# Gathers counted by edge steps instead of by (step, window) pairs in a two-layer graph attention kernel

### What is the reference?

```python
kj = k[src] + e                                   # e = (edge_attr @ W_edge.T) @ We.T
alpha = einsum('ehc,ehc->eh', q[dst], kj) * scale
alpha = segment_softmax(alpha, dst)
out = segment_sum((v[src] + e) * alpha[..., None], dst)
x = layernorm(x + (beta * x_r + (1 - beta) * out) @ W_m2n.T)   # beta: a sigmoid gate
```

```python
scores = sum(q[dst] * k[src], -1) * scale + edge_weight * we + be
out = segment_sum(v[src] * segment_softmax(scores, dst)[:, None], dst)
```

### What does the change do?

The gathers of a layer run over the 391 steps, once each, into a ring of 16 slots, with the source indices held in SBUF for the whole run. A pair finds the slot of its step in a table: VectorE (and in layer 1 TensorE) reads eight slots into registers at the head of each chunk and addresses the rows with them. SyncE reads five table entries for each pair and, when the step's gather has landed, raises a semaphore that VectorE waits for. GpSimd reads for eight steps at a time the number of the pair at which each step starts, and waits against those registers. The second pair of a step loads edge features that are zero, since the first has already added them to the rows; a drain orders the two adds. In layer 1 all rows are fetched, and the dot products use another VectorE instruction. The marking of indices outside of the window goes.

```diff
+SLOTS = 2 * CH
...
+        def held(ap, slot):
+
+            return ap[:, bass.ds(slot, 1), :, :].rearrange("p o j n -> p (o j) n")
+
+        def load_row(engine, ap):
+
+            return nc.values_load_multi_w_load_instructions(ap, engines=[engine])[1]
...
-                    t = sp.value_load(tw_int[0:1, 0, bass.ds(g, 1)])
-                    w = sp.value_load(tw_int[0:1, 1, bass.ds(g, 1)])
+                    t, w, te, even, odd = load_row(ENGINE.SP, pair_tab[0:1, g, 0:5])
+                    landing[g] = even, odd
...
-                        sp.dma_start(ea[place][0:DR, :], a["eaT"][:, bass.ds(t * SUPER, SUPER)])\
+                        sp.dma_start(ea[place][0:DR, :], a["eaT"][:, bass.ds(te * SUPER, SUPER)])\
...
+                def tell_landed(g):
+
+                    even, odd = landing.pop(g)
+                    sp.wait_ge(s["gathered"][0], even)
+                    sp.wait_ge(s["gathered"][1], odd)
+                    sp.sem_inc(s["landed"], 1)
...
                         if more(c, st + 2):
                             load_ahead(c, par, st)
+                        tell_landed(CH * c + st)
...
-                def emit(c, par, scores, sums):
-                    for st in range(CH if scores else 0):
-                        b, n = st % 2, CH // 2 * c + st // 2
-                        pool.wait_ge(L.idx_sem[st], L.idx_before + 16 * (c + 1))
-
-                        after(pool, s["msg" if L is L0 else "agg"], CH * (c - 2) + st + 1)
-                        after(pool, s["score"], CH * c + st - LEAD + 1)
-                        after(pool, s["gathered"][b], 64 * n)
-                        for j in range(JT):
-                            pool.indirect_dma_start(
-                                out=L.rows[par][:, st, j, 0:D], out_offset=None, in_=L.table,
-                                in_offset=bass.IndirectOffsetOnAxis(ap=idx[par][:, st, j:j + 1], axis=0),
-                                bounds_check=None if L is L0 else N - 1, oob_is_err=L is L0)\
-                                .then_inc(s["gathered"][b], 16)
-                chunks(pool, emit)
+                summed = s["msg" if L is L0 else "agg"]
+                starts = {}
+
+                for t in range(NS):
+                    if t % 8 == LEAD - 1:
+                        k = t - LEAD + 1
+                        starts.update(zip(range(k, k + 8), load_row(ENGINE.Pool, start_tab[0:1, k:k + 8])))
+                    if t >= LEAD:
+                        stand_by(pool, gate, s["score"], starts[t - LEAD + 1])
+                    if t >= SLOTS:
+                        stand_by(pool, gate, summed, starts.pop(t - SLOTS + 1))
+                    after(pool, s["gathered"][t % 2], 64 * (t // 2))
+                    for j in range(JT):
+                        pool.indirect_dma_start(
+                            out=L.rows[:, t % SLOTS, j, 0:D], out_offset=None, in_=L.table,
+                            in_offset=bass.IndirectOffsetOnAxis(ap=src_all[:, t * JT + j:t * JT + j + 1], axis=0))\
+                            .then_inc(s["gathered"][t % 2], 16)
...
+            t0, new = t_of[0:1, :], fresh[0:1, :]
+            v.tensor_copy(pair_tab[0:1, :, 0], t0)
+            v.tensor_scalar(pair_tab[0:1, :, 1], w_of[0:1, :], float(NW - 1), None, ALU.min)
+            v.memset(fresh[0:1, 0:1], 0.0)
+            v.tensor_tensor(fresh[0:1, 1:NPAIR], t_of[0:1, 1:NPAIR], t_of[0:1, 0:NPAIR - 1], ALU.is_equal)
...
+            v.tensor_tensor(pair_tab[0:1, :, 2], t0, new, ALU.add)
+            v.tensor_copy(slot_tab[0:1, :], slot_i)
...
-                    b, n = st % 2, CH // 2 * c + st // 2
-                    v.wait_ge(s["gathered"][b], 64 * (n + 1))
+                    b = st % 2
+                    v.wait_ge(s["landed"], CH * c + st + 1)
                     v.wait_ge(s["e"], CH * c + st + 1)
-                    kv = kv_rows[par][:, st, :, :].rearrange("p j (m n) -> p j m n", m=2)
+                    kv = held(kv_rows, slot[CH * c + st]).rearrange("p j (m n) -> p j m n", m=2)
                     v.tensor_tensor(kv, kv, e_ps(b).rearrange("p (j n) -> p j n", j=JT).unsqueeze(2)
                                     .to_broadcast([P, JT, 2, DM]), ALU.add).then_inc(s["added"], 1)
...
-                    g, b, n = CH * c + st, st % 2, CH // 2 * c + st // 2
-                    v.wait_ge(s["gathered"][b], 64 * (n + 1))
+                    g, b = CH * c + st, st % 2
+                    v.wait_ge(s["landed"], g + 1)
                     v.wait_ge(s["q"], g + 1)
+                    x1 = held(x1_rows, slot.pop(g))
                     for j in range(JT):
-                        i = v.tensor_tensor_reduce(
-                            out=prod[:, j, :], in0=x1_rows[par][:, st, j, 0:D], in1=q_ps(L, b)[:, j * D:(j + 1) * D],
-                            scale=1.0, scalar=0.0, op0=ALU.mult, op1=ALU.add,
-                            accum_out=score[par][:, st * JT + j, 0:1])
+                        i = v.scalar_tensor_tensor(
+                            out=prod[:, j, :], in0=x1[:, j, 0:D], scalar=1.0, in1=q_ps(L, b)[:, j * D:(j + 1) * D],
+                            op0=ALU.mult, op1=ALU.mult, accum_out=score[par][:, st * JT + j, 0:1])
                     i.then_inc(s["score"], 1)
...
-                    if L is L0:
-                        v.tensor_scalar(beyond[:, :], inside[:, :], -float(NO_NODE), float(NO_NODE), ALU.mult, ALU.add)
-                        yield
-                        own = idx[par][:, :, 0:JT]
-                        for b in range(2):
-                            v.wait_ge(s["gathered"][b], 64 * (CH // 2) * (c + 1))
-                        v.tensor_tensor(own, own, beyond[:, :].rearrange("p (s j) -> p s j", j=JT), ALU.add)\
-                         .then_inc(s_owned, 1)
...
+                        slot.update(zip(range(CH * c, CH * c + CH),
+                                        load_row(ENGINE.DVE, slot_tab[0:1, CH * c:CH * c + CH])))
...
+                            if not sums or st >= 2:
+                                v.drain()
                             add_edges(c, par, st + 1)
...
+                    summed = msg[st % OHS] if L is L0 else held(x1_rows, slot.pop(g))
                     for j in range(JT):
-                        i = mm(agg_ps(L, b), oh[:, st % OHS, j, :],
-                               msg[st % OHS][:, j, :] if L is L0 else x1_rows[par][:, st, j, :], j == 0, j == JT - 1)
+                        i = mm(agg_ps(L, b), oh[:, st % OHS, j, :], summed[:, j, :], j == 0, j == JT - 1)
                     i.then_inc(s["agg"], 1)
```

More of the change, by code:

```diff
@@ L15 @@
 from concourse import mybir
-F32, BF16, I32 = mybir.dt.float32, mybir.dt.bfloat16, mybir.dt.int32
+F32, BF16, I32, U16 = mybir.dt.float32, mybir.dt.bfloat16, mybir.dt.int32, mybir.dt.uint16
 ALU = mybir.AluOpType
 ACT = mybir.ActivationFunctionType
+ENGINE = mybir.EngineType
 AX = mybir.AxisListType
@@ L133, in build @@
         keep_tab = sb("keep_tab", [P, NPAIR])
-        tw_int = sb("tw_int", [1, 2, NPAIR], I32)
+        pair_tab = sb("pair_tab", [1, NPAIR, 8], U16)
+        slot_tab = sb("slot_tab", [1, NPAIR], U16)
+        start_tab = sb("start_tab", [1, SG * P], U16)
+        src_all = sb("src_all", [P, NS * JT], I32)
         last_pair = sb("last_pair", [P, 4])
@@ L139, in build @@
         ps = ctx.enter_context(nc.psum_tensor("ps", [P, 8, 512], F32))
-        idx = [sb(f"idx{b}", [P, CH, 4 * JT], I32) for b in range(2)]
+        idx = [sb(f"idx{b}", [P, CH, 3 * JT], I32) for b in range(2)]
         dst_row = [sb(f"dst_row{b}", [P, SUPER], I32) for b in range(PLACES)]
@@ L145, in build @@
         ea = [sb(f"ea{b}", [P, SUPER]) for b in range(PLACES)]
[L146 to L149, removed]
+        pair_no, t_of, w_of = [dst_row[b][:, 0:NPAIR].bitcast(F32) for b in range(3)]
+        row_i, slot_i, even_i = (dst_row[3][0:1, 0:NPAIR], ea[0][0:1, 0:NPAIR].bitcast(I32),
+                                 ea[1][0:1, 0:NPAIR].bitcast(I32))
+        fresh, rest = ea[2][:, 0:NPAIR], ea[3][:, 0:NPAIR]
+        ew = [i[:, :, 2 * JT:3 * JT].bitcast(F32) for i in idx]
+        rows = sb("rows", [P, SLOTS * JT * (D + 1)])
+        space = [rows[:, b * CH * JT * (D + 1):(b + 1) * CH * JT * (D + 1)] for b in range(2)]
+        kv_rows = rows[:, 0:SLOTS * JT * D].rearrange("p (s j n) -> p s j n", s=SLOTS, j=JT)
+        x1_rows = rows[:, :].rearrange("p (s j n) -> p s j n", s=SLOTS, j=JT)
         oht = [sb(f"oht{b}", [P, SUPER], BF16) for b in range(PLACES)]
@@ L278, in edge_sems @@
             names = ("oht", "e", "q", "score", "masked", "turned", "pens", "ends", "arranged", "carries", "spreadback",
-                     "full", "fullT", "below", "prob", "shrink_in", "shrink", "so_in", "so", "msg", "msgp", "agg",
+                     "landed", "full", "fullT", "below", "prob", "shrink_in", "shrink", "so_in", "so", "msg", "msgp", "agg",
                      "acc", "first", "added")
```

(56 more changed lines are left out.)

25 lines of the change are left out of this document (9 added, 16 removed).

### What did one profiled run look like?

How to read it: one execution, slowest core, us unless ns; L and a number is a source line. 1 busy time by engine, 2 the same in 40 slices (tenths; PEclk the granted TensorE clock), 3 DMA queues, 4 the chain that set the end, 5 groups by cost and what they waited for, 6 DMA issues and landing times. The chain is left out here.

```text
span 7034.9 us, 104662 instructions
## 1 busy us (share of the span) xinstructions
PE 4387.1 (62%) x26899; PEld 3592.8 (51%) x26899; DVE 4250.9 (60%) x14513; ACT 1742.2 (25%) x4325; POOL 3766.1 (54%) x4032
## 2 busy tenths in 40 slices
PE   6556556555555555556656666666666666666688
PEld 3445555555555554555434545544444445544577
DVE  5555556555655565556645656666565666656678
ACT  1344444444444444445310000000000000000032
POOL 1555555555555555554245555565565555555455
PEclk8677776777777777777978887788887888778899
DMA  6555555555555555554445665556566656656422
GB/s 170 153 149 155 157 153 155 156 152 153 155 153 151 154 160 153 157 149 126 115 131 152 155 155 157 155 158 156 153 157 151 151 157 158 160 150 160 117 78 71
DMA packets 777206, 1039.57 MB, mean 148 GB/s; under 512 B 206911, under 2 KB 528272, under 8 KB 776608
## 3 DMA queue, kind: packets, MB, share of 16 engines
q1 hardware_dynamic: 466736, 499.53, 27.5%
q0 software_dynamic: 169040, 436.01, 23.2%
q10 hardware_dynamic: 140832, 97.33, 4.4%
HBM read 929.76 MB, written 128.40 MB: 150 GB/s over the span
## 5 line engine op out<-in xcount | busy, mean ns | idle before, releaser
L582 POOL DMA_INDIRECT rows<-kv_d,idx x1760 | 1711.8, 973 | 1561.8 <-DVE score L928 831.4
L582 POOL DMA_INDIRECT rows<-x_d,idx x1760 | 1766.9, 1004 | 1260.0 <-DVE score L939 613.6
L1291 PE MATMUL ps<-qw,oht 128*128 128x128 bf16 (+2 forms) x12320 | 1354.4, 264 | 236.7 <-issue 181.6
L1291 PE MATMUL ps<-rows,oh 128*128 128x257 f32 x3520 | 1093.8, 469 | 479.3 <-DVE oh L1069 342.6
L1291 PEld LDWEIGHTS ps<-qw,oht 128*128 128x128 bf16 x12320 | 1110.1, 112 | 501.3 <-issue 266.3
L1291 PEld LDWEIGHTS ps<-rows,oh 128*128 128x128 f32 x3520 | 793.6, 235 | 643.2 <-DVE oh L1069 379.0
L939 DVE CUSTOM_DVE_ANT_0 prod<-rows,ps 128x256 f32<-128x256 f32 x1760 | 637.0, 418 | 734.2 <-remote 299.0
L1291 PE MATMUL ps<-msg,oh 128*128 128x132 f32 x3520 | 687.1, 350 | 548.0 <-issue 274.5
L1291 PEld LDWEIGHTS ps<-msg,oh 128*128 128x128 f32 x3520 | 589.8, 249 | 619.7 <-issue 367.7
L708 ACT ACTIVATE pen_r<-ps 128x128 f32<-128x128 f32 (+1 forms) x110 | 29.9, 272 | 3078.2 <-PE ps L1371 2094.1
L1291 PE MATMUL ps<-w_c,ea 128*128 128x128 f32 x3520 | 678.6, 346 | 147.4 <-issue 101.4
(11 more groups left out here) (205 smaller groups left out, 4422.5 us busy)
## 6 DMA issues: line engine op xcount, KB each, us to landing
dst_row<-in_dst_row SPq DMA_DIRECT2D x880, 256.0 KB
qw<-q_d SPq DMA_DIRECT2D x440, 192.8 KB
acc_d<-acc ACTq DMA_DIRECT2D x440, 128.5 KB
ea<-in_eaT SPq DMA_DIRECT2D x440, 128.0 KB
qw<-q_d SPq DMA_DIRECT2D x440, 96.0 KB
acc_d<-acc ACTq DMA_DIRECT2D x440, 66.0 KB
rows<-kv_d,idx POOLq DMA_INDIRECT x1760
rows<-x_d,idx POOLq DMA_INDIRECT x1760
```

The source lines that it names most:

```text
L582: pool.indirect_dma_start(out=L.rows[par][:, st, j, 0:D], out_offset=None, in_=L.table, in_offset=bass.IndirectOffsetOnAxis(ap=idx[par][:, ...
L1291: return pe.matmul(out_, lhsT=lhsT, rhs=rhs, start=first, stop=last)
```

### How fast was the old version?

| | |
|---|---|
| time, median of 3 runs | 7051.79 us (7028.42 to 7068.22) |
| profiled execution | 7036.72 us, span 7034.9 us |
| TensorE | busy 4387.1 us (62%) |
| VectorE | busy 4250.9 us (60%) |
| GpSimd | busy 3766.1 us (54%) |
| ScalarE | busy 1742.2 us (25%) |
| queue of the gathers | 436.01 MB, 23.2% of the 16 DMA engines' time |
| SyncE's queue and other loads | 499.53 MB, 27.5% |
| all DMA | 1039.57 MB, mean 148 GB/s |

### What was predicted before the run?

The prediction took VectorE's chain, including its waits for rows, to set the pace, not GpSimd's gathers. It summed 230 us saved less 170 us paid to 60 us less, 6,990 us, with a range of 6,800 to 7,190.

### What happened to the run time?

New time over old: 1.0102, so slower.

The kernel takes 7110.23 us in the median of ten runs (7096.12 to 7144.12), against 7043.07 us for the kernel before in ten runs beside it (7020.05 to 7068.22). The ratio is 1.0102, with a 95% interval of 1.0082 to 1.0122: the change makes the kernel 1.0% slower, some 70 us. The forecast was 6,990 us and faster; the time lies inside its range, the direction is wrong.

What follows compares the result with a forecast made beforehand.

Steps and rivals of the forecast that it cites:

- the news: Word of a gather's landing passing through SyncE; counted with layer 0's drains and register addresses in 60 us paid.
- 170 us on the chain of each chunk: Serial cost added by the change: 110 us of VectorE's register reads plus 60 us of drains, register addresses and landing news.
- 110 us for the eight-register reads: VectorE reads eight registers at the head of each of 110 chunks, at about 1 us each.
- the forecast's own saving of 230 us: A good third of 655 us that VectorE waits for rows, saved because pairs sharing a step need no gather.
- the 0.76 us between two issues of SyncE: SyncE's time from one issue's end to the next, with one register read and a wait between; basis for the read price.
- the 60 us: Cost put on more drains in layer 0, addresses from registers, and news of a landing passing through SyncE.
- The place of the reads: VectorE's reads stand at the head of each of 110 chunks, where the chain stands still; 110 us.
- three waits of VectorE: Waits for rows: 129 us before layer 0's adds, 227 before layer 1's dots, part of 299 with no queue named.
- The wait that was named after the rows: VectorE's 227 us before the dots of layer 1, taken as waiting for gathered rows and on the path.
- The largest wait, 454 us before the accumulation: VectorE's wait before the accumulation, said to belong to the stores of the sums and to stay; 454 us.
- 360 us of GpSimd's time per layer: Gather work removed with 49 of 440 pairs: 196 busy calls and as many fixed gaps, nearly all off the path.
- 1,261 us: GpSimd's idle time in layer 1, beside 1,767 us busy; 614 us of it waiting for VectorE's scores.

### Why was the prediction wrong?

**The main cause.** VectorE reads eight registers at the head of each of 110 chunks. One such read took 1.83 us, 201 us in all, and VectorE stood idle 215.7 us before the first instruction of a chunk, where it had stood idle 0.4 us. With the reads, one register address for each chunk and the other instruction for the dot products put alone into the kernel before, it took 2.7% longer (1.0238 to 1.0300), about 187 us; with all eight addresses 2.1% (1.0172 to 1.0250). Nearly all of it was paid in layer 1 (below). The whole change costs 1.0%, since other parts of it give time back.

**The sum, as measured.** In percent of the kernel before: VectorE's and TensorE's reads and addresses together +2.6, of which TensorE's alone were nothing that can be told (1.0012, interval 0.9995 to 1.0029); SyncE's five reads for a pair and the news of a landing through it +1.1; the two together 3.64%, or 256 us of 7,043. The change measured 1.02%, or 72 us. So what remains (98 fewer steps gathered over the two layers, indices that stay in SBUF, no marking, the loads of zero features, the drains, GpSimd's own reads, all rows fetched in layer 1) gives 184 us back. This is a difference between runs on different chips, uncertain by some 40 us; a kernel with those parts alone was not tried.

**The cost was undersized: this step turned the sign.** The forecast put 170 us on the chain of each chunk: 110 us for the eight-register reads at about 1 us each, and 60 us for drains, register addresses and the news. Measured were 256 us, drains not counted: with the forecast's own saving of 230 us that alone makes the kernel slower, by 26 us. The reads were guessed from the 0.76 us between two issues of SyncE with a read of one register between. That gap does not tell the price of eight: one register took 0.27 us, five 1.06, eight 1.83, about 0.22 us for each further one. Eight times the trace's one-register read, 8 x 0.27 = 2.2 us, would have been nearer than 1 us. The news and SyncE's longer reads, inside the 60 us, cost 74 us by themselves.

**The place of the reads was right for one layer.** The forecast said that the chain stands still while VectorE reads. Each layer has the same 55 reads, 101 us of them, and they did not cost the same. Two kernels on one chip show it, each in one profiled execution: the kernel before with TensorE's reads and addresses alone, which cost nothing that can be told, and with VectorE's alone. From the first chunk head of a layer to its last (window: length; busy times; clock, DMA share, GB/s), layer 0 and layer 1 of the first and then of the second:

```profile
156.30:3245.70 3089.40, 1797.23 (x12535) 1590.66 (x12536) 1800.23 (x4007) 1456.02 (x3412) 1682.53 (x1734) 0.72 0.57 155
3581.20:6534.60 2953.40, 1905.34 (x10781) 1470.05 (x10782) 1787.93 (x7978) 38.50 (x159) 1748.63 (x1743) 0.80 0.61 158
...
156.20:3270.50 3114.30, 1839.40 (x12537) 1649.30 (x12537) 1799.82 (x4007) 1454.44 (x3412) 1693.63 (x1735) 0.71 0.57 154
3603.90:6667.90 3064.00, 1935.54 (x10785) 1492.82 (x10785) 1790.99 (x7978) 38.50 (x159) 1749.97 (x1744) 0.79 0.59 152
```

VectorE's reads and addresses cost 25 us in layer 0 and 111 us in layer 1. A second pair, on another chip, without any reads and with both engines' reads and addresses, gives 23 and 137 us. In layer 0 VectorE idles 99 us more at the chunk heads, as in layer 1, but it waits less elsewhere, so that its idle time in the layer grew by only 24 us (by 105 us in layer 1). With the read moved into the third pair of the chunk before, the kernel after took 0.65% less time, 46 us. This too came from layer 1: each measured against a kernel without reads on its own chip, layer 1 is 56 us longer with the reads moved and 122 us with them at the heads, and layer 0 is 30 and 34 us shorter.

**The saving had about the forecast size, but not for the reason given.** The forecast saved 230 us, a third of three waits of VectorE that it put down to rows that had not landed. That this is near the 184 us is luck, for in the kernel before no pair waited for its rows. Gathers landed about 2 us after the end of their issue in both kernels, and in the kernel before the rows lay ready a median of 15.8 us (layer 0) and 24.0 us (layer 1) before VectorE used them, never under 0.5 us. The wait that was named after the rows was misread. The timeline of the kernel before shows one of its 67 cases (start us, us, engine line operation [idle before <- releaser]):

```profile
4997.13 1.00 POOL L582 DMA_INDIRECT rows<-x_d,idx  x1 [0.30 <-issue]
4998.43 0.99 POOL L582 DMA_INDIRECT rows<-x_d,idx  x1 [0.30 <-issue]
4999.73 1.00 POOL L582 DMA_INDIRECT rows<-x_d,idx  x1 [0.30 <-issue]
5001.04 0.99 POOL L582 DMA_INDIRECT rows<-x_d,idx  x1 [0.30 <-issue]
...
5030.94 1.57 PE L1291 MATMUL ps<-qw,oht 128*128 128x256 bf16 x16
...
5032.57 0.42 DVE L939 CUSTOM_DVE_ANT_0 prod<-rows,ps 128x256 f32<-128x256 f32 x1 [3.80 <-DMA rows<-x_d,idx]
```

The four gathers of this pair were issued by 5002.03, 30 us before the dot. TensorE's spread queries end at 5032.51, and the dot starts 0.06 us later: it waited for TensorE. The gathers of a later pair raise the same semaphore, and the row names the one that raised it last.

The largest wait, 454 us before the accumulation, the forecast gave to the stores of the sums and left as it was. In the trace of the kernel before these waits end on semaphores that only TensorE's sums raise, and in the changed kernel 244 us of them are left. The "remote" part of the dots' waits ends on the semaphore of TensorE's spread queries, too.

**What the gathers cost instead.** A gather is not waited for, but others are held up while it is issued. With the gathers of 49 more steps, unused, added to each layer the changed kernel went from 1.0102 to 1.0907 times the kernel before (7707.51 us), which is 5.8 us for each. GpSimd's own time for one is 5.0 us, four calls of 0.95 us with 0.30 us before each, so the kernel paid for them in full and a little more, although GpSimd still waited about 2,200 us for scores and rows came no later. In one stretch of that run, late in a row of gathers, VectorE was busy 1.22 of 8.70 us, and SyncE's three issues took 7.2 us instead of 1.1. Over the whole trace of the kernel before, VectorE is busy 68% of the time in which GpSimd doesn't gather, over 75% in the first step of an unbroken row of gathers, about 35% in the second and 10 to 13% in later ones. So the premise that 360 us of GpSimd's time per layer are "nearly all off the path" was wrong too, to the forecast's own advantage. The 360 us are also too many: 196 calls of 0.97 to 1.00 us, with 0.30 us before each, are about 250 us, and GpSimd's busy time fell by 205 and 278 us. (One idle time that the forecast reads as 1,261 us is 1,260 in its row. Neither enters its sum.)

**By layer.** From the mean time between chunk heads, the changed kernel is 34 us faster over layer 0 and 122 us slower over layer 1. So the loss stands in the layer in which VectorE's reads were paid for, and is about as large as their price there. Whether fetching all rows, which only layer 1 does, adds to it wasn't tried.

**What stays open.** What SyncE's issues and TensorE's signals queue on while GpSimd gathers isn't shown by any run. Why layer 0 has room for the reads and layer 1 has not is seen only in that VectorE's other waits shrink. How much of the 184 us comes from the gathers, and why an added one costs 5.8 us where the 98 dropped ones gave at most 184 / 98 = 1.9 us each, isn't settled either: the run meant to spread the extra gathers did not spread them. The register addresses were seen as idle time and not in the time: where the trace names what ended a dot's wait, the dot most often starts 0.48 us later (90 of 234 dots), and 0.13 us later in the kernel before (141 of 207).

### What carries over to other kernels?

Price a register read by its number of registers, from a row of a read on the same chip, and ask which engine does it and where: on VectorE at the chunk heads 101 us of reads cost 111 us in layer 1, addresses included, and 25 us in layer 0, and on TensorE they cost nothing that could be told. Idle time in front of an instruction is not yet time of the kernel: compare the stretches of each layer too. Before a wait is put down to a gather, look up that gather's own issue and landing and the end of the other inputs; a wait on a semaphore that later gathers raise too can be put down to them, although the rows had been there for long. Work that is off the path by its own waits can still hold others up while it is issued: look at what the other engines do in those stretches before calling it free, and make sure that a part tried alone is really in the program.

### What did the hardware show that was not expected?

- A register read grows nearly in line with its registers: 0.27 us for one and 1.06 for five on SyncE, 1.83 for eight on VectorE, 1.82 on GpSimd, 1.92 on TensorE.
- Late in a long row of indirect DMAs issued by GpSimd, SyncE's issues and what VectorE and TensorE pass to each other come late: in one stretch of 8.7 us TensorE's rows are busy 0.39 us and VectorE's 1.22, at an unchanged DMA share (0.57 beside 0.58). An extra step of four gathers, which nothing waited for, cost 5.8 us of the kernel's time for 5.0 us of GpSimd's.
- The instruction that replaced the dots' own takes the same time: 0.42 us for one, 1.45 us for the four of a pair in both kernels.
- The same register reads cost a quarter of their own time in one layer and all of it in the other: 25 us beside 111 us for 55 reads of 1.83 us and their addresses.
